# Seven dense row groups moved from the third stage of a two-layer graph network kernel into the seam ahead of it and into the softmax behind it

### What is the reference?

```python
x = _layernorm(x + gnn(x))        # messages of [x[src], x[dst]] @ W_msg + b_msg, summed by dst, then W_upd
h = (x @ W.T).reshape(n, 4, 32)   # attention layer, 4 heads, self loops added
alpha = leaky_relu(a_src[src] + a_dst[dst])
e = exp(alpha - segment_max(alpha, dst)[dst]); e = e / segment_sum(e, dst)[dst]
out = segment_sum(h[src] * (e + 1), dst)
x = _layernorm(x + out)
```

### What was edited?

C takes 52 groups in place of 59: one in each step, two in steps 44, 46 and 48 (before: two in steps 2, 7, 12 and so on up to 47). Groups 89 and 90 (`gap`) run in the seam, groups 143 to 147 (`between`) at the end of C and in the softmax. A, B and D keep their counts. The five groups of the softmax have a DVE part of one reciprocal of 128x4 (`scale_of`); their copy (`keep_xt_d`) and their multiply (`scale_rows`) are on ACT. `spread_terms` stands ahead of step 0. The wide reciprocal of the softmax is cut into four of 128x196. In the seam SP issues the first four ring loads and two loads of the search ahead of B's last three stores.

```diff
-    C_MORE = range(2, NV, 5)
+    C_MORE = (44, 46, 48)
+    G_N, S_N = 2, 5
...
+        gap = [group(G0 + m) for m in range(G_N)]
+        between = [group(S0 + m) for m in range(S_N)]
...
             over_b_steps(step_b)
-            store_h(NV - 2)
-            store_y(NV - 1, 0)
-            store_node(NV - 1, None, 0)
...
             for v in range(4):
                 load_ys(v)
+            for u in early:
+                load_src(u)
+            load_x(ahead(gap[0]))
+            store_y(NV - 1, 0)
+            store_h(NV - 2)
+            store_node(NV - 1, None, 0)
+            store_out(LAST_B)
+            load_x(ahead(gap[1]))
             store_h(NV - 1)
...
             e4(NV - 2)
+            transpose_x(gap[0])
+            make_yz(LAST_B)
             e3(NV - 1, (NV - 1) % 2)
+            transpose_x(gap[1])
             e4(NV - 1)
+            make_yz(gap[0])
...
             keep_h(NV - 2)
+            dense_stats(LAST_B)
             keep_e3(NV - 1)
             keep_h(NV - 1)
+            dense_stats(gap[0])
...
+            def scale_rows(g):
+
+                n, u, k = g
+                act.wait_ge(out_stored[k], 16 * u)
+                act.wait_ge(s_made, 2 * n + 2)
+                for half in range(2):
+                    for j in range(2):
+                        c = 2 * half + j
+                        last = nc.scalar.activation(out_st[:, k, c * D:(c + 1) * D],
+                                                    bank[:, YZ_BANK + half, (2 * j + 1) * D:(2 * j + 2) * D], ACT.Identity,
+                                                    scale=s_z[:, half, j:j + 1])
+                    last.then_inc(out_ready, 1)
+
+            keep_xt_d(between[0])
+            keep_xt_d(between[1])
+            dense_stats(between[0])
+            scale_rows(between[0])
+            keep_xt_d(between[2])
+            dense_stats(between[1])
+            scale_rows(between[1])
             nc.scalar.activation(eps_col[:, 2:3], eps_col[:, 0:1], ACT.Exp)
...
+            def scale_of(g):
+
+                n, u, k = g
+                dve.wait_ge(root_done, 2 * n + 2)
+                v_.reciprocal(s_z[:, :, :], root_z[:, :, :]).then_inc(s_made, 2)
+
+            spread_terms()
             over_c_steps(step_c)
             make_r2(NV - 1)
+            finish_dense(LAST_C)
             keep_h2(NV - 1, (NV - 1) % 2)
...
-            finish_dense(LAST_C)
+            scale_of(between[0])
```

More of the change, by code:

```diff
@@ L479, in _ @@
             sp.wait_ge(e1_made, NV)
+            early = [u for u in range(A_NU, A_NU + 4) if u % 4 < 2]
             for v in range(4):
                 load_ys(v)
+            for u in early:
[6 more added lines that the diff above has]
+            load_x(ahead(gap[1]))
             store_h(NV - 1)
@@ L486, in _ @@
                 for u in searches(v):
-                    load_src(u)
+                    if u not in early:
+                        load_src(u)
+            store_out(gap[0])
             def step_c(v, i, s, gs, first):
@@ L529, in _ @@
             store_out(LAST_C)
+            for g in between:
+                load_x(ahead(g))
+                if g is not between[0]:
+                    store_out(prior(g))
             def step_d(v, i, s, g, done):
@@ L539, in step_d @@
                     store_late(v - 3)
+                if v == 0:
+                    store_out(between[-1])
                 if done is not None:
@@ L907, in step_c @@
                     make_yz(prior(g))
[L908 to L911 removed]
+                if not first:
                     c4(v - 1, (s + 1) % 2)
+            soft_matmul(SOFT_BACK1, back_from[:, :], hA[:, :, 0], bank[:, 6, 0:H])
             over_c_steps(step_c)
+            transpose_x(between[0])
             make_yz(LAST_C)
@@ L1067, in _ @@
             keep_c3(NV - 1, (NV - 1) % 2)
[L1068 to L1074, removed]
-            nc.scalar.activation(eps_col[:, 3:4], eps_col[:, 0:1], ACT.Sqrt, bias=eps_col[:, 1:2])
             def keep_xt_d(g):
@@ L1085, in keep_xt_d @@
                 nc.scalar.copy(dst4, src4).then_inc(xt_ready, 1)
+            def scale_rows(g):
[16 more added lines that the diff above has]
+            scale_rows(between[1])
+            nc.scalar.activation(eps_col[:, 2:3], eps_col[:, 0:1], ACT.Exp)
+            act.wait_ge(soft_dve, SOFT_EXP)
+            nc.scalar.activation(hB[:, :, :], hB[:, :, :], ACT.Exp).then_inc(soft_act, 1)
+            act.wait_ge(soft_dve, SOFT_EXP2)
+            nc.scalar.activation(hC[:, :, :], hC[:, :, :], ACT.Exp).then_inc(soft_act, 1)
+            nc.scalar.activation(eps_col[:, 3:4], eps_col[:, 0:1], ACT.Sqrt, bias=eps_col[:, 1:2])
+            keep_xt_d(between[3])
+            dense_stats(between[2])
+            scale_rows(between[2])
+            keep_xt_d(between[4])
+            for g in between[3:]:
+                dense_stats(g)
+                scale_rows(g)
             def root(v, s):
@@ L1550, in step_c @@
                     finish_dense(prior(g))
-                if first:
-                    spread_terms()
-                else:
+                if not first:
                     keep_h2(v - 1, (s + 1) % 2)
@@ L1592, in _ @@
             assert chain["soft"] == SOFT_BACK2
+            scale_of(between[1])
             dve.wait_ge(soft_dve, chain["soft"])
@@ L1615, in _ @@
             soft(v_.scalar_tensor_tensor(heads(hD), heads(hA), TINY, heads(hC), ALU.max, ALU.add))
-            soft(v_.reciprocal(heads(hD), heads(hD)))
+            for h in range(H):
+                last = v_.reciprocal(hD[:, h, :], hD[:, h, :])
+                if h == 0:
+                    scale_of(between[2])
+            soft(last)
             soft(v_.tensor_tensor(heads(hA), heads(hD), bc(is_last), ALU.mult))
@@ L1619, in _ @@
             assert chain["soft"] == SOFT_BACK3
+            scale_of(between[3])
             dve.wait_ge(soft_dve, chain["soft"])
@@ L1710, in step_d @@
                     self_part(v, s)
+                    if v == 0:
+                        scale_of(between[4])
                     edge_sum(v, 2)
```

21 lines of the change are left out of this document (18 added, 3 removed).

### What did one profiled run look like?

The page is one execution under the profiler, slowest core; times in us unless marked ns, Lnnn a source line. Parts: engine busy times, 40 slices in busy tenths (PEclk is TensorE's granted clock), DMA queues, the critical chain, the costliest instruction groups (busy, mean ns, idle before and its releaser), DMA issues.

```text
span 1293.2 us, 25675 instructions
## 1 busy us (share of the span) xinstructions
PE 1106.1 (86%) x6652; PEld 896.7 (69%) x6760; DVE 1016.3 (79%) x4022; ACT 840.3 (65%) x3439; POOL 821.5 (64%) x836
## 2 busy tenths in 40 slices
PE   2999999999999999999589999999269999999910
PEld 2888888888888888888478787778135555555500
DVE  5667777778888888888588999898788888888820
ACT  0666665566777777777377888788337777777710
POOL 5766666666565655560557767676017777777776
PEclk9999999999999999999699999999679999999955
DMA  3677777765777777675566666665228888888631
GB/s 86 179 222 215 210 217 207 213 210 172 235 238 236 231 236 234 227 239 191 160 189 209 190 205 206 200 200 179 94 91 273 273 261 266 266 264 271 197 106 40
DMA packets 161092, 263.16 MB, mean 203 GB/s; under 512 B 31293, under 2 KB 50155, under 8 KB 160947
## 3 DMA queue, kind: packets, MB, share of 16 engines
q1 hardware_dynamic: 131250, 222.47, 52.5%
q0 software_dynamic: 29696, 39.05, 12.2%
HBM read 143.79 MB, written 130.26 MB: 212 GB/s over the span
## 4 chain that ended last, share of the span: by engine, by line
PE 31%; DVE 23%; POOL 19%; issue 13%; ACT 12%; DMA 1%; SPq 0%; DVEq 0%; ACTq 0%; POOLq 0%
POOL out L664 16%; PE bank L735 10%; ACT squares L965 5%; ACT squares_e L965 4%; DVE rows L1497 3%; PE bank L761 3%; PE bank L762 3%; DVE delta L1386 3%; PE bank L741 3%; DVE bank L1320 3%; PE bank L720 2%; POOL out L673 2%; PE bank L732 2%; DVE y_e L1394 2%; DVE out_st L1270 2%
## 5 line engine op out<-in xcount | busy, mean ns | idle before, releaser
L735 PE MATMUL bank<-w_yz,x_t 128*128 128x256 f32 x1568 | 406.8, 382 | 7.1 <-DVE out_st L1270 2.2
L965 ACT ACTIVATE squares<-bank 128x256 bf16<-128x256 f32 (+1 forms) x784 | 292.6, 380 | 100.1 <-PE bank L735 99.3
L735 PEld LDWEIGHTS bank<-w_yz,x_t 128*128 128x128 f32 x1568 | 300.2, 191 | 56.4 <-issue 0.8
L664 POOL DMA_INDIRECT out<-rows,dst_inner x196 | 217.7, 1111 | 110.8 <-issue 65.9
L634 POOL DMA_INDIRECT ring<-y_rows,q_i x196 | 197.0, 1005 | 117.0 <-DMA ring<-src_rows 60.7
L593 POOL DMA_INDIRECT ring<-in_x,heads_all x196 | 187.0, 954 | 119.9 <-PE bank L741 74.9
L593 POOL DMA_INDIRECT ring<-in_x,src_i x196 | 185.3, 946 | 89.7 <-issue 53.4
L1270 DVE TENSOR_TENSOR out_st<-bank,s_z 128x256 f32<-128x256 f32 x392 | 166.2, 424 | 13.4
L1265 DVE RECIPROCAL s_z<-root_z 128x2 f32<-128x2 f32 x392 | 63.4, 162 | 123.1 <-ACT root_z L980 122.1
L965 ACT ACTIVATION_READ_ACCUMULATOR squares<-bank 128x1 f32 (+1 forms) x784 | 158.1, 202 | 0.0
L732 PE MATMUL bank<-bias_yz,ones_b 128*128 128x512 bf16 (+1 forms) x311 | 118.9, 382 | 16.7 <-DVE out_st L1270 16.6
(11 more groups left out here) (285 smaller groups left out, 2299.8 us busy)
## 6 DMA issues: line engine op xcount, KB each, us to landing
x_in<-in_x SPq DMA_DIRECT2D x195, 256.0 KB
out<-out_st SPq DMA_DIRECT2D x195, 256.0 KB
src_rows<-delta SPq DMA_DIRECT2D x49, 256.0 KB, 4.0
y_rows<-y_e SPq DMA_DIRECT2D x49, 256.0 KB
node_rows<-node SPq DMA_DIRECT2D x49, 256.0 KB, 3.4
h_rows<-delta SPq DMA_DIRECT2D x49, 256.0 KB
ring<-src_rows SPq DMA_DIRECT2D x49, 256.0 KB, 4.3
ring<-node_rows SPq DMA_DIRECT2D x49, 256.0 KB, 3.9
```

The costliest lines, as they stand in the source:

```text
L664: pool.indirect_dma_start(out[:, :], bass.IndirectOffsetOnAxis(ap=dst_inner[0:EARLY, t:t + 1], axis=0), rows[0:EARLY, t, :], None, bounds_ ...
L735: mm = pe.matmul(bank[0:parts, b, j * 256:j * 256 + 256], x_t[:, k % 2, r:r + parts], w_yz[:, :], start=False, stop=True, skip_group_check ...
L965: return nc.scalar.activation(squares_to, in_, ACT.Square, scale=float(D) ** -0.5, accum_out=out1)
```

### How fast was the old version?

| | us |
|---|---|
| median of 3 runs (1294.89 to 1295.58) | 1295.21 |
| the profiled execution: its time | 1294.92 |
| its span, first to last instruction | 1293.2 |
| first to last gather of stage C, POOL | 622.60 to 899.60 |
| last `keep_h2` of C starts, DVE | 911.72 |
| first scatter of D, POOL | 960.94 |
| mean granted TensorE clock | 0.951 |

### What happened to the run time?

The edit saved 1.3% of the run time.

The changed kernel takes 1278.39 us (median of 4 runs, 1277.57 to 1281.08), the kernel before, on the same chip, 1295.39 (1294.89 to 1296.59). The ratio is 0.9871 (95%: 0.9854 to 0.9888): 17 us, 1.3%, faster. The forecast was 1275.0, in a range of 1270 to 1283. The profiled execution took 1278.96 us with a span of 1277.2; its mean granted clock is 0.965 (0.951 before).

What follows compares the result with a forecast made beforehand. Stage C was taken as bound by the consumers, whose second dense groups stall POOL's gathers. Terms -19.8 - 0.9 + 0.5 + 0 = -20.2 on 1294.92 gave 1274.7, median 1275.0 us, range 1270 to 1283.

Steps and rivals of the forecast that it cites:

- C's second groups, -19.8: Stage C: without most second groups POOL runs unstalled at 5.2 us a step; 19.8 of 22.5 lost us return.
- The 2.7 us allowed for start and slow gathers: Stage C: loss left to POOL, 1.0 us for slow gathers and 1.7 us for the start.
- The seam: Before C: two groups fit VectorE's waits, ring loads go out earlier; first gather at 621.7, -0.9 us, bounds -2 and +1.
- The fragile margin: Start of C: fifth ring load landed at 643.8 against a gather due about 643.7; 3 us later would stall POOL as much.
- End of C, +0.5: Last gather's end to last `keep_h2`: 12.6 us against 12.1, so +0.5, bounds -1 and +4.
- Softmax and D's start, 0: Softmax and D's first sums: five groups fit beside VectorE's work; 0 taken, between +2 and -2.5 us.
- full clock in the softmax too: Softmax rival: TensorE regains full clock and no stall is left, another 2.5 + 2.7 us, 1268 to 1270.5; chance 0.06.
- slower: Softmax rival: five groups run in series, 11.3 us a group; at 13 us a group 1303 us; chance 0.03.
- the change did what it says: Stage C; the opposing rival: ring loads late for another reason, C keeps 277 us, 1292.6 to 1297.8; chance 0.03.
- the forecast (up to 1278): Whole kernel: C paced by POOL, 1270.5 to 1278 us; chance 0.66.
- the half gain: Start and end of C, softmax: POOL stalls, more lag or `scale_of` waits take 3 to 13 us; 1278 to 1288; chance 0.22.

Runs made afterwards that it cites:

- Experiment 5: Changed kernel without the seam's groups, stores and `spread_terms` as in the kernel before, second groups in steps 8, 16, 24, 32, 40: 1272.06 us, ratio 0.9816.
- experiment 1: Changed kernel with the last `y_rows` store and the `h` store of step 47 ahead of the four ring loads: 1274.17 us, ratio 0.9845.
- experiment 2: Changed kernel with only one store ahead of the ring loads: `h` store alone 1276.41 us, ratio 0.9862; `y_rows` store alone 1279.17 us, ratio 0.9873.
- experiment 3: Changed kernel with stage C's three second groups in steps 12, 24, 36 in place of 44, 46, 48: 1272.04 us, ratio 0.9826.
- Experiment 7: Kernel before with extra unread TensorE matmuls in the softmax: with 51, 1294.14 us, ratio 0.9989; with 76, 1294.06 us, ratio 0.9987.
- the second run of experiment 7: Kernel before with 76 extra unread matmuls on TensorE in the softmax: 1294.06 us, ratio 0.9987.
- experiment 4: Changed kernel with both stores ahead of the ring loads and second groups in steps 12, 24, 36: 1268.16 us, ratio 0.9795.

### Why the prediction held, and where it failed

*C's second groups, -19.8: right in mechanism from step 7 on, -16.8 in size.* POOL keeps 5.2 us a step there, and consumers with one group a step hold it up nowhere. But not every stall of before was a second group, as the text says, and the longest was not 5.00 us. POOL's 21st and 25th gather in the kernel before:

```profile
651.94 1.00 POOL L634 DMA_INDIRECT ring<-y_rows,q_i  x1 [2.33 <-DMA ring<-src_rows]
...
663.13 1.00 POOL L634 DMA_INDIRECT ring<-y_rows,q_i  x1 [5.16 <-DMA ring<-src_rows]
```

Some 7 of the 19 us of stalls stand here, in the first seven steps, behind `spread_terms` and the second group of step 2. Experiment 5 has `spread_terms` in the same place and no second group ahead of step 8; POOL then waits 3.70 us at the 21st gather and not at the 25th. So about half of these 7 us was `spread_terms`, which the change moves but does not take out. The 2.7 us allowed for start and slow gathers were 5.7, and 4.8 of them lie in the first six steps: the gather that begins step 6 starts at 661.81, 36.0 us after the first, where six steps of 5.2 would be 31.2. That is the late start, below.

*The seam: this step failed.* The text says of the stores behind the loads that their "readers come much later". `store_h` does not only feed readers: it empties the buffer that the next `keep_h` writes. That wait stood in the code and has the length of the store's landing, and it took the place of the 4.74 us that VectorE waited before, which I had counted as room that ends by itself at 622 (there `keep_h` waited 2.27 us for TensorE and for no store). `store_y` was mis-sized in the same way: I took an issue at 618.1, it was 619.89 (the four ring loads took 2.94 us to issue, where I had 0.5 each), and the landing took over 5 us behind loads. The first gather came at 625.80 (bound: 623.5). Experiments 1 and 2 split the two: both stores ahead bring 3.4 us, `store_y` alone nothing, and `store_h` alone takes POOL's stalls away (5.7 us of idle time ended by ring loads become 2.4, in eight waits of the fixed 0.3) but leaves the first gather late, at 627.71. The fragile margin was named ("just hidden"; "if it were 3 us later POOL would stall for as much"): the load was 5 us later, and part of it was covered only because the first gather was late as well.

*End of C, +0.5: right,* 12.38 against 12.6, partly by luck: two terms of the sum were off and nearly cancel. The lag that C brings into these steps was 8.3 us, not 7.5, and the first step with two groups lasted 7.44 us, 2.2 over POOL's pace, where the sum has 3.3. That three steps at the end cost this, the prediction had worked out; that they need not stand there, experiment 3 showed: 5.5 us of the 12.4 go.

*Softmax and D's start, 0: mis-sized.* They gave 3.4 back, mostly by the mechanism of the rival "full clock in the softmax too" (2.5 there), which I gave 0.06. The same two stretches in the kernel before, from the last `keep_h2` to the first `weight` and on to the first scatter:

```profile
911.72:948.86 37.14, 6.35 (x14) 3.14 (x14) 33.02 (x70) 4.06 (x6) 0.19 (x1) 0.53 0.22 71
948.86:960.94 12.08, 9.99 (x28) 5.16 (x28) 8.13 (x29) 4.22 (x16) 0.00 (x0) 0.76 0.28 87
```

TensorE was busy 20.93 us of the stretch instead of 6.35, its granted clock 0.81 instead of 0.53, and at D's start 1.00 instead of 0.76. The carries' waits shrank by 0.7 together, the maximum's by 0.9 (2.31 us from the start of the operation on `junk` to the one that reads the matmul before, 1.37 now, with a group's finish gone from the gap), D's first by 1.9. Experiment 7 shows 2.5 of the 3.4 by the clock alone. The other 0.9 is not separated; a part of it is the finish that left, since with 76 extra matmuls and the finish still there the gap at the maximum is 1.81 us. The Trainium skill, "TensorE: Matmul & The Clock Gate", part 1, says that sustained work brings full clock back: this trace (0.81 for 0.53, then 1.00) and the second run of experiment 7 (1.00 at D's start) agree. `scale_rows` takes 1.15 us, not the 1.5 of the earlier trace rows.

The Trainium skill, "ScalarE: Activation LUTs", section "What ACT_TABLE_LOAD costs", names a drain of some 1.38 us beside the load. Here the load starts at 911.97, where `scale_rows` ended at 911.96, and the next activation starts 0.02 us behind its end, at 913.27: no drain shows, as before.

*The rivals.* The groups didn't run in series (slower), and from step 7 on the stalls went with the second groups (so the change did what it says). By the bounds given, 1278.39 lies just outside the forecast (up to 1278) and inside the half gain: the loss at the start is of the size that case allowed for, from a cause it didn't name. That the sum came out within 3.4 us of the forecast is partly luck: the seam and stage C together are 7.1 us worse, and the softmax and the start of D, put at 0, give half of that back. D's +0.8 stays open; D took 332.4 to 333.0 us in the versions with groups in the softmax and 332.3 before.

### What carries over to other kernels?

When DMAs are reordered on a queue, ask of each store not only who reads its target, but who waits to write its source again: with one buffer, the store's landing is a wait on the engine that fills it. An engine that starts with several loaded buffers gained nothing here from an earlier start alone (experiment 2); follow the first load that needs the consumers. Extra work in the steps of a paced loop was free in its middle where slack took it up (experiment 3), not where an earlier delay was still being made up (experiment 5), and was paid at its end: three groups cost 5.5 us there.

### What was not expected of the hardware?

A store came to its end later behind loads. In the changed kernel `keep_h` began 4.1 us after the issue of the `h_rows` store of step 46 (613.93 to 618.05), which went out ahead of the ring loads, and 5.9 us after that of step 47 (620.37 to 626.25), behind four ring loads, two search loads, a load of x and a store; both times this store ended its wait. The stretch from the last `keep_h2` to the first scatter, in which VectorE does the same work, was 2.5 us shorter with matmuls added on TensorE, whose granted clock rose. POOL pauses for 1.43 or 1.44 us, ended by nothing that the profile shows, ahead of the 22nd gather in both kernels and in every version whose 21st gather stood behind a gap of 0.6 us or more; in the three where that was the usual 0.30 (experiment 1, the `h` store alone, experiment 4) the pause is 0.30 to 0.58. What it is stays open.
